# Score banks, dummy matmuls and gate rows in the first attention of a two-layer kernel

## The chip, the cores and the metric

The program runs on one core of one Trainium2 chip. The metric is the device time of one execution in microseconds (us). Five engines run at once and meet through semaphores: TensorE (PE; its weight loads stand as PEld), VectorE (DVE), ScalarE (ACT), GpSimd (POOL), and SyncE (SP), which only issues DMAs here.

## What is computed

Two transformer layers on x of shape (8, 256, 128). Both have adaLN modulation, attention with 16 heads of size 8, and a mixture of experts. The change is in the first attention and around it. For every batch b of 8:

```python
w1 = softmax(einsum('bhts,...', q1, k1) * hs**-0.5)
w2 = softmax(einsum('bhts,...', q2, k2) * hs**-0.5)
wei = w1 - lamb * w2
out = einsum('bhts,bhsd->bhtd', wei, v)     # then layer norm, gamma, beta, (1 - lamb)
```

The result is multiplied by a gate, a row per batch computed from silu(c) @ wmod and kept at least 0.25 away from zero, and added to x. Then come a layer norm, routing over 16 experts (softmax, top 2, the top 128 tokens per expert), the experts, the second attention (with clip and decay) and the second mixture of experts.

## The kernel before

**Scores twice.** The 16 heads times 2 weight sets are 32 score tiles of 256x256 for each batch (two halves of 128 rows, one PSUM bank each). Each is computed twice. The A scores are for the maxima only: DVE reduces the bank to `negmax` (`take_max`, L905). The maxima are split in a high and a low part, turned by TensorE (`turn_max`, L1297), copied by ACT (`copy_max`, L650) and sent by DMA as extra contraction rows into `stack`. The B scores, 18 tiles later (`B_LAG`), have the maximum subtracted in the matmul; ACT takes their exponential into `probs` (`exp_fill`, L631). A and B of one step are four matmuls of 32 rows that run pairwise side by side (`fill`, L1269 and L1273).

**One pass.** `body(b)` is written out for every engine and has eight ticks u of four fills j, so 32 fills for a batch. Around them: the value product of a round of four tiles before the last fill of a tick (`pv`, L1289, 16 matmuls), the turning of a group's result (`turn_pv`, L1305) before the third fill of odd ticks, `turn_max` before a third fill of even ticks (and in tick 7), the q and k projection of the next batch after tick 5 (`project`, L1316), and the v projection at tick 0 (L1328). ACT copies a group's value product out of PSUM (`copy_pv`, L637) at the end of even ticks.

**Banks.** Two for A (`ps_a`), two for B (`ps_b`), two for the value product (`ps_pv`), two for the rest (`ps_m`). So A fill n waits for maximum n-2 and B fill m for exponential m-2.

**Dummy matmuls.** `keep_warm` (L1250) is a bf16 matmul of 512 columns whose result nobody reads. There is one before the first A fill of each tick. Its operand is `spread`, which ACT writes (L712) before `body(0)`.

**Loops.** `run_loop` runs body(-1), `first`, body(0), `aside`, body(1), body(2), then a hardware loop for batches 3 to 6, then body(7) to body(9) with `last` before body(9). The second attention uses it too.

**Gate rows.** `gates` (L868 on) is a chain of 15 small DVE steps before body(0), each waiting for the one before it, counted on `s_set`; POOL then sends the table out (`rows_out`), and TensorE waits for all 20 steps of `s_set` before its body(0) (`before_first`). After the last body come routing on DVE with a top-k chain of 16 `max`/`match_replace` pairs (L1029, L1030), then the masks (L1423) and experts (L1436).

Of the kernel before, what the change touches and what calls it, by code (L numbers as in the profile page):

```python
# [23 lines left out]
W9_STEPS = 19  # L24
EARLY_HIDDEN = 6
B_LAG = 18

# [26 lines left out]
def build(nc, x, early, late, rows, b2, wup, rb2, out):  # L54
    ctx = ExitStack()
    with ctx:
# [16 lines left out]
        ps_a, ps_b, ps_pv, ps_m = banks[0:2], banks[2:4], banks[4:6], banks[6:8]  # L73

# [44 lines left out]
        s_setg = sem("setup_gpsimd")  # L119

# [5 lines left out]
        spare = sb("spare", [128, 64])  # L126
# [329 lines left out]
        def _(gp):  # L456
            gp.memset(zeros[:, :], 0.0).then_inc(s_const, 1)
# [66 lines left out]
            def rows_out():  # L524

                gp.wait_ge(s_set, 20)
                gp.dma_start(rows_d[:, :], tab8[:, :, :].rearrange("b a c -> b (a c)")).then_inc(s_rows_d, 16)

            def rows_in():

                gp.wait_ge(s_rows_d, 16)
                gp.dma_start(tabs[:, :, :, :].rearrange("p b a c -> p (b a c)"),
                             rows_d.rearrange("b x -> (b x)").unsqueeze(0).broadcast_to([128, B * 6 * C])
                             ).then_inc(s_tabs, 16)
                gp.wait_ge(s_late, 16)
                gp.wait_ge(s_b2, 16 * B)
                for b in range(B):
                    ins = gp.tensor_scalar(b2m[:, b, :], b2t[:, :], wl("blocks", b, 1), None, ALU.mult)
                ins.then_inc(s_gs, 1)

            gp.wait_ge(s_xin, 16)
            run_loop(gp, body, rows_in, past=2, first=rows_out)
# [78 lines left out]
        def _(act):  # L621

            act.wait_ge(s_in, 16)
            nc.scalar.activation(silu_t[:, :], we("ct"), ACT.Exp, scale=-1.0).then_inc(s_seta, 1)

# [8 lines left out]
            def copy_pv(b, g):  # L634
                act.wait_ge(s_pv, 8 * b + 2 * g + 2)
                ge(act, s_otr, 4 * b + g - 1)
                nc.scalar.activation(ot[:, g % 2, :], ps_pv[g % 2][:, :], ACT.Copy).then_inc(s_ot, 1)  # L637
# [14 lines left out]
            def body(b):  # L652
                for u in range(8):
                    pb, poff, pr = pv_round(b, u)
# [30 lines left out]
                    if pr % 2 and has(b, poff):  # L685
                        copy_pv(pb, pr // 2)
# [22 lines left out]

            def spreading():  # L710
# [4 lines left out]
            run_loop(act, body, past=2, first=spreading, last=before_last)  # L715
# [6 lines left out]
            nc.scalar.activation(route[:, :], ps_a[1][:, 0:T], ACT.Copy).then_inc(s_rtc, 1)  # L722

# [122 lines left out]
        def _(dve):  # L846
# [20 lines left out]
            def gates():  # L867

                dve.wait_ge(s_setp, 2)
                flat = lambda t: t[:, :, :].rearrange("p a c -> p (a c)")  # L870
                link(nc.vector.tensor_copy(flat(gate8), ps_a[0][0:8, :]))
                link(nc.vector.tensor_scalar(flat(gpos), flat(gate8), 0.0, None, ALU.is_ge))
                link(nc.vector.tensor_scalar(flat(gmax), flat(gate8), 0.25, None, ALU.max))
                link(nc.vector.tensor_tensor(flat(gmax), flat(gmax), flat(gpos), ALU.mult))
                link(nc.vector.tensor_scalar(flat(gate8), flat(gate8), -0.25, None, ALU.min))
                link(nc.vector.tensor_scalar(flat(gpos), flat(gpos), -1.0, 1.0, ALU.mult, ALU.add))
                link(nc.vector.tensor_tensor(flat(gate8), flat(gate8), flat(gpos), ALU.mult))
                link(nc.vector.tensor_tensor(flat(gate8), flat(gate8), flat(gmax), ALU.add))

                dve.wait_ge(s_setp, 4)  # L880
                link(nc.vector.tensor_copy(lam_c[:, 0:1], ps_b[0][:, 0:1]))
                link(nc.vector.tensor_scalar(lam_c[:, 1:2], lam_c[:, 0:1], -1.0, 1.0, ALU.mult, ALU.add))
                link(nc.vector.tensor_copy(flat(gam8), ps_a[1][0:8, :]))
                link(nc.vector.tensor_tensor(tab8[:, 0:2, :], gam8[:, 0:2, :], gate8[:, 0:1, :].broadcast_to([8, 2, C]),
                                             ALU.mult))
                link(nc.vector.tensor_scalar(tab8[:, 0:2, :], tab8[:, 0:2, :], lam_c[0:8, 1:2], None, ALU.mult))
                link(nc.vector.tensor_tensor(tab8[:, 2:4, :], gam8[:, 2:4, :], gate8[:, 1:2, :].broadcast_to([8, 2, C]),
                                             ALU.mult))
                link(nc.vector.tensor_copy(tab8[:, 4:6, :], gate8[:, 2:4, :]))
                assert steps[0] == 20  # L890
# [11 lines left out]
            def take_max(b, u, j):  # L902
# [3 lines left out]
                                        ps_a[j % 2][:, :].rearrange("p (t k) -> p t k", t=NT), AX.X, ALU.max,  # L906
# [72 lines left out]
            run_loop(dve, body, past=2, first=gates, aside=fold)  # L979
# [247 lines left out]
        def _(pe):  # L1227
# [21 lines left out]
            def keep_warm(bank):  # L1249
                mm(bank[:, :], spread[:, 0:128], spread[:, 0:512], start=True, stop=True)  # L1250

            def fill(b, u, j, bb, off, r, jj):

                if has(b, 0):
# [11 lines left out]
                for t in range(NT):  # L1266
                    if has(b, 0):
                        rows_a = slice(32 * j, 32 * j + 32)
                        ins_a = mm(ps_a[j % 2][:, t * T:(t + 1) * T], stack[rows_a, g, 0, w, t * 128:(t + 1) * 128],  # L1269
# [10 lines left out]
            def pv(b, r):  # L1280

                g, w = r // 2, r % 2
                pe.wait_ge(s_exp, 32 * b + 4 * r + 4)
                pe.wait_ge(s_vc, 2 * b + 1 + g // 2)
                if w == 0:
                    ge(pe, s_ot, 4 * b + g - 1)
                for t in range(NT):
                    for j in range(J):
                        ins = mm(ps_pv[g % 2][32 * j:32 * j + 32, w * T:(w + 1) * T], v32[:, t, J * g + j, :],  # L1289
                                 probs[:, r % 2, j, t * T:(t + 1) * T], start=(t == 0), stop=(t == NT - 1))  # L1290
                ins.then_inc(s_pv, 1)
# [28 lines left out]
            def body(b):  # L1320
                for u in range(8):
                    pb, poff, pr = pv_round(b, u)
                    for j in range(4):
                        bb, off, r, jj = b_step(b, u, j)
                        if u == 0 and j == 0 and has(b, 0):
# [11 lines left out]
                        if j == 3 and has(b, poff):  # L1337
                            pv(pb, pr)
# [75 lines left out]
            ins.then_inc(s_rt, 1)  # L1414
            pe.wait_ge(s_ge, 16)
# [235 lines left out]
```

## Time and profile before

| | us |
|---|---|
| median of 3 runs | 838.42 (837.47 to 848.2) |
| the profiled execution | 830.06 |
| its span | 828.3 |

The page gives busy time by engine, the same in 40 slices of the span, the granted TensorE clock by slice (9 is full), the chain of work that ended last, and groups of equal instructions with the idle time before them. The rows are in the section ahead of the prediction.

### The profile page before, as it was taken

Reading aid. Unit: us, or ns where it says so; the run is one execution under the profiler, and the core shown is the slowest. Engines: PE = TensorE matmul, PEld = TensorE weight load, DVE = VectorE, ACT = ScalarE, POOL = GpSimd, SP = SyncE. Lnnn points to the kernel's source line nnn. Section 1 sums busy time; section 2 is a strip of 40 time slices with the busy share of each in tenths; the row PEclk is TensorE's granted clock in tenths of the full one; section 3 lists DMA queues with packets and bytes.
Section 4 is the critical chain, followed back from the end, with each engine's and each line's share of the span. In section 5 each row is a group of like instructions: output and inputs, shape, how many; then the busy total and the mean of one; then the engine's idle time right before and its main releaser. Section 6 shows DMA issues by size and latency. Waiting matters only on the chain.

```text
span 828.3 us, 17060 instructions
## 1 busy us (share of the span) xinstructions
PE 702.0 (85%) x5377; PEld 477.7 (58%) x5408; DVE 537.7 (65%) x1278; ACT 488.8 (59%) x1052; POOL 281.4 (34%) x450
## 2 busy tenths in 40 slices
PE   6688988888898899891866899898889878999996
PEld 4354545555554554340765566565556567989895
DVE  3765777777777773048555978888888813653445
ACT  1245766766766674451014888899889966253431
POOL 1300032230413213120465677777777810000000
PEclk9666999999999995586886989999999998999999
DMA  7432112211211210000001210121012000000000
GB/s 283 137 101 59 42 45 56 52 42 41 62 40 43 60 44 2 0 1 0 1 10 42 51 40 21 46 51 38 23 41 51 2 1 1 8 8 13 6 7 14
DMA packets 17050, 32.81 MB, mean 40 GB/s; under 512 B 4498, under 2 KB 9787, under 8 KB 16484
## 3 DMA queue, kind: packets, MB, share of 16 engines
q1 hardware_dynamic: 16820, 28.95, 13.0%
q0 software_dynamic: 176, 3.17, 1.0%
q8 instruction: 30, 0.49, 0.2%
q14 instruction: 24, 0.20, 0.1%
HBM read 8.95 MB, written 1.07 MB: 12 GB/s over the span
## 4 chain that ended last, share of the span: by engine, by line
PE 61%; DVE 13%; ACT 12%; issue 9%; POOL 3%; DMA 1%; DVEq 1%; ACTq 1%; SPq 0%; POOLq 0%
PE bank L1269 11%; PE bank L1289 9%; PE bank L1585 8%; PE bank L1532 5%; PE bank L1460 4%; ACT prob L742 3%; PE bank L1471 3%; DVE negmax L905 2%; PE bank L1450 2%; PE bank L1297 2%; ACT hid L799 2%; PE bank L1373 2%; PE bank L1316 2%; DVE negmax L1097 2%; PE bank L1305 2%
## 5 line engine op out<-in xcount | busy, mean ns | idle before, releaser
L905 DVE TENSOR_REDUCE negmax<-bank 128x2 f32<-128x512 f32 x256 | 170.8, 688 | 78.6 <-PE bank L1269 75.4
L631 ACT ACTIVATE probs<-bank 128x512 f32<-128x512 f32 x256 | 149.4, 601 | 105.8 <-PE bank L1273 105.4
L579 POOL TENSOR_TENSOR dec<-clip,w_late 128x512 f32<-128x512 f32 x128 | 138.9, 1091 | 50.3 <-DVE clip L1090 45.2
L1269 PE MATMUL bank<-stack 32*128 32x256 f32 x512 | 123.5, 351 | 25.1 <-DVE negmax L905 15.1
L1273 PE MATMUL bank<-stack 32*128 32x256 f32 x512 | 124.6, 352 | 3.4 <-ACT probs L631 3.4
L742 ACT ACTIVATE prob<-dec,negmax 128x256 f32<-128x256 f32 x256 | 116.6, 510 | 17.3 <-DVE negmax L1097 15.9
L1269 PEld LDWEIGHTS bank<-stack 32*128 32x128 f32 x512 | 75.7, 201 | 87.3 <-DVE negmax L905 44.1
L1090 DVE TENSOR_SCALAR clip<-bank 128x512 f32<-128x512 f32 x128 | 87.1, 681 | 31.1 <-PE bank L1450 29.4
L1460 PE MATMUL bank<-w_early,prob 128*128 128x128 f32 x512 | 86.9, 294 | 15.3 <-ACT prob L742 14.9
L799 ACT ACTIVATE hid<-bank,w_late 128x256 f32<-128x256 f32 x144 | 57.3, 473 | 70.1 <-PE bank L1532 70.0
L1097 DVE TENSOR_REDUCE negmax<-dec 128x2 f32<-128x512 f32 x128 | 86.2, 674 | 0.0
L1289 PE MATMUL bank<-probs,v 128*32 128x256 f32 x1024 | 78.2, 429 | 3.5 <-ACT probs L631 3.4
L751 ACT ACTIVATE probt<-bank 128x512 f32<-128x512 f32 x128 | 75.8, 592 | 8.8 <-PE bank L1460 8.6
L1273 PEld LDWEIGHTS bank<-stack 32*128 32x128 f32 x512 | 75.3, 200 | 9.2 <-ACT probs L631 5.5
L1460 PEld LDWEIGHTS bank<-w_early,prob 128*128 128x128 f32 x512 | 55.5, 144 | 36.0 <-ACT prob L742 23.7
L1450 PE MATMUL bank<-stack 32*128 32x256 f32 x256 | 65.8, 340 | 5.6 <-DVE clip L1090 2.9
L1532 PE MATMUL bank<-h4s,w1s 128*128 128x256 f32 x432 | 63.8, 297 | 5.3 <-ACT hid L799 4.7
L1585 PE MATMUL bank<-w_late,hid 128*128 128x128 f32 x576 | 67.2, 275 | 0.9 <-ACT hid L799 0.9
L1585 PEld LDWEIGHTS bank<-w_late,hid 128*128 128x128 f32 x576 | 65.6, 191 | 1.4 <-ACT hid L799 1.1
L1532 PEld LDWEIGHTS bank<-h4s,w1s 128*128 128x128 f32 x432 | 55.5, 193 | 12.3 <-ACT hid L799 10.4
L1450 PEld LDWEIGHTS bank<-stack 32*128 32x128 f32 x256 | 39.0, 192 | 33.9 <-issue 20.7
L376 POOL TENSOR_TENSOR spare<-half 128x1 f32<-128x1 f32 x46 | 8.9, 192 | 141.2 <-PE bank L1588 87.7
(227 smaller groups left out, 959.4 us busy)
## 6 DMA issues: line engine op xcount, KB each, us to landing
stack<-hl SPq DMA_DIRECT2D x96, 128.0 KB
stack<-hl SPq DMA_DIRECT2D x128, 64.0 KB, 2.1
w_late<-in_late SPq DMA_DIRECT2D x1, 3379.0 KB, 14.6
tabs<-table_rows POOLq DMA_DIRECT2D x1, 3072.0 KB, 11.4
w_early<-in_early SPq DMA_DIRECT2D x1, 1160.0 KB, 5.3
x_all<-in_x SPq DMA_DIRECT2D x1, 1024.0 KB, 7.3
out<-x_all SPq DMA_DIRECT2D x8, 128.0 KB, 1.9
stack<-zeros SPq DMA_DIRECT2D x32, 16.0 KB
```

The source lines that it names most:

```text
L579: gp.tensor_tensor(dec[:, u % 4, :], clip[:, u % 2, :], wl("decay"), ALU.mult).then_inc(c_mul, 1)
L631: nc.scalar.activation(probs[:, r % 2, j, :], ps_b[j % 2][:, :], ACT.Exp, scale=SCALE0).then_inc(s_exp, 1)
L742: ins = nc.scalar.activation(prob1[:, h % 2, t * T:(t + 1) * T], dec[:, h % 4, t * T:(t + 1) * T], ACT.Exp, bias=negmax1[:, h % 4, t:t + 1])
L905: nc.vector.tensor_reduce(negmax[:, u // 2, u % 2, :, j], ps_a[j % 2][:, :].rearrange("p (t k) -> p t k", t=NT), AX.X, ALU.max, negate=Tru ...
L1097: nc.vector.tensor_reduce(negmax1[:, h % 4, :], dec[:, h % 4, :].rearrange("p (t k) -> p t k", t=NT), AX.X, ALU.max, negate=True).then_inc ...
L1269: ins_a = mm(ps_a[j % 2][:, t * T:(t + 1) * T], stack[rows_a, g, 0, w, t * 128:(t + 1) * 128], stack[rows_a, g, 1, w, :], start=True, stop ...
L1273: ins_b = mm(ps_b[jj % 2][:, t * T:(t + 1) * T], stack[rows_b, gb, 1, wb, t * 128:(t + 1) * 128], stack[rows_b, gb, 0, wb, :], start=True, ...
L1289: ins = mm(ps_pv[g % 2][32 * j:32 * j + 32, w * T:(w + 1) * T], v32[:, t, J * g + j, :], probs[:, r % 2, j, t * T:(t + 1) * T], start=(t = ...
L1450: ins = mm(ps_a[h % 2][:, t * T:(t + 1) * T], stack1[rows_j, g, 0, t * 128:(t + 1) * 128], stack1[rows_j, g, 1, :], start=True, stop=True)
L1460: ins = nc.tensor.transpose(ps_b[h % 2][:, k * T + t * 128:k * T + (t + 1) * 128], prob1[:, h % 2, t * T + k * 128:t * T + (k + 1) * 128], ...
L1532: ins = mm(ps_b[(i + f2) % 2][:, k * T:(k + 1) * T], w1s[:, wp, cols], h4s[:, i, xp, :], start=(wp + xp == 0), stop=(wp == 1))
L1585: mm(o, hid[:, i, f, t * 128:(t + 1) * 128], wl("w2b", f * C, C), start=(f % 2 == 0), stop=(f % 2 == 1 and f >= 2))
```

## The change

- The A scores get a third bank (`ps_s`: banks 0, 1, 4). Fill n now waits for maximum n-3.
- The value product has one bank (`ps_o`: bank 5). `pv` is cut in halves: t=0 before the last fill of a tick, t=1 before the first fill of the next tick. `copy_pv` moves from the end of an even tick to the next, odd tick, after its first exponential; `pv` of the next group waits for it.
- `keep_warm` reads `dummy`, which POOL sets at the start. There is one of 256 columns before every fill with A and B, two of 512 before every fill with A alone (the first 18), one of 512 before every fill with B alone (the last 18).
- 56 dummy matmuls of 512 columns stand after the turning of the routing table, while DVE does the top-k.
- `run_loop` has no hardware loop any more: all passes are straight code, in both attentions, on all engines.
- ACT copies `gate8`, `gam8` and `lam_c` out of PSUM. TensorE waits for these copies (`s_rowc`) and for `dummy`, not for the gate chain; the other 12 steps are four parts in ticks 0 to 3 of DVE's body(0). `rows_out` follows POOL's body(0). `spread` is written by ACT after the routing table is copied.

```diff
+        ps_s, ps_o = [banks[0], banks[1], banks[4]], banks[5]
...
-            with eng.Fori(1 + past, B - 1) as b:
-                body(b)
-            for b in range(B - 1, B + past):
+            for b in range(1 + past, B + past):
...
+            gp.memset(dummy[:, :], 1.0).then_inc(s_dum, 1)
...
             def rows_in():
+                rows_out()
...
+            act.wait_ge(s_setp, 2)
+            nc.scalar.activation(gate8[:, :, :].rearrange("p a c -> p (a c)"), ps_a[0][0:8, :],
+                                 ACT.Copy).then_inc(s_rowc, 1)
...
                         if has(b, off):
                             exp_fill(bb, r, jj)
+                        if j == 0 and qr % 2 and has(b, qoff):
+                            copy_pv(qb, qr // 2)
...
-                    if pr % 2 and has(b, poff):
-                        copy_pv(pb, pr // 2)
...
-            run_loop(act, body, past=2, first=spreading, last=before_last)
+            run_loop(act, body, past=2, first=rows_copied, last=before_last)
...
+            spreading()
...
-                link(nc.vector.tensor_copy(flat(gate8), ps_a[0][0:8, :]))
...
+            def gates(part):
+
+                if part == 0:
+                    dve.wait_ge(s_rowc, 3)
...
+                    if b == 0 and u < 4:
+                        gates(u)
...
-                    ge(pe, s_a_max, n - 1)
-                    if j == 0:
-                        keep_warm(ps_a[j % 2])
+                    ge(pe, s_a_max, n - 2)
+                    if has(b, off):
+                        keep_warm(ps_s[n % 3], WARM)
+                    else:
+                        for _ in range(2):
+                            keep_warm(ps_s[n % 3], 512)
+                elif has(b, off):
+                    if u == 0 and j == 0:
+                        pe.wait_ge(s_a_max, 32 * B)
+                    keep_warm(ps_s[j % 2], 512)
...
-            def pv(b, r):
+            def pv(b, r, t):
...
-                if w == 0:
-                    ge(pe, s_ot, 4 * b + g - 1)
...
+                    if w == 0:
+                        ge(pe, s_ot, 4 * b + g)
...
+                        if j == 0 and has(b, qoff):
+                            pv(qb, qr, 1)
...
-                            pv(pb, pr)
+                            pv(pb, pr, 0)
...
-                pe.wait_ge(s_set, 20)
-                pe.wait_ge(s_gs, 1)
+                pe.wait_ge(s_rowc, 3)
+                pe.wait_ge(s_dum, 1)
...
+            for _ in range(TOPK_WARM):
+                keep_warm(ps_m[0], 512)
```

## Rows read from the trace of the kernel before

**Rows 1.** The page: granted clock by slice, and the maxima's group (busy us, mean ns, idle).
```profile
PEclk9666999999999995586886989999999998999999
...
L905 DVE TENSOR_REDUCE negmax<-bank 128x2 f32<-128x512 f32 x256 | 170.8, 688 | 78.6 <-PE bank L1269 75.4
```
**Rows 2.** Chain that ended last in order of time: start us, us, what.
```profile
54.21 2.44 PE bank L1316 x8
...
94.57 1.92 PE bank L1316 x8
...
174.88 1.00 PE bank L1289 x16
...
201.70 1.93 PE bank L1316 x8
...
237.32 1.92 PE bank L1316 x8
...
274.34 1.93 PE bank L1316 x8
...
318.04 1.86 PE bank L1289 x16
...
329.64 1.86 PE bank L1289 x16
```
**Rows 3.** Busy time by stretch: start:end, us, engines, granted clock, DMA share, GB/s.
```profile
27.90:55.20 27.30, 21.97 (x97) 13.44 (x100) 18.23 (x39) 5.35 (x10) 7.71 (x16) 0.50 0.42 148
...
311.20:341.90 30.70, 27.46 (x164) 14.27 (x157) 6.75 (x22) 14.85 (x30) 7.51 (x12) 0.50 0.01 2
...
379.50:400.00 20.50, 5.84 (x27) 5.02 (x28) 15.45 (x48) 0.42 (x1) 0.00 (x0) 0.50 0.00 0
```
**Rows 4.** TensorE's groups in one steady pass, 166.07 to 201.70: busy, mean ns, idle before.
```profile
L1269 PE MATMUL bank<-stack 32*128 32x256 f32 x64 | 14.7, 326 | 3.3 <-DVE negmax L905 1.8 <-issue 0.8
L1289 PE MATMUL bank<-probs,v 128*32 128x256 f32 x128 | 8.6, 385 | 0.4 <-ACT probs L631 0.4
...
L1297 PE MATMUL bank<-w_early,mhl 128*8 128x128 f32 x16 | 2.4, 272 | 1.0 <-ACT vs L676 1.0
```
**Rows 5.** Weight loads in order of time, around a dummy between two fills.
```profile
180.80 0.18 PEld L1269 LDWEIGHTS bank<-stack 32*128 32x128 f32 x1 [0.41 <-DVE negmax L905]
...
181.23 0.10 PEld L1250 LDWEIGHTS bank<-spread 128*128 128x128 bf16 x1
181.55 0.18 PEld L1269 LDWEIGHTS bank<-stack 32*128 32x128 f32 x1 [0.23 <-issue]
```
**Rows 6.** All engines in order of time, two fills of a steady pass.
```profile
206.97 0.18 PEld L1269 LDWEIGHTS bank<-stack 32*128 32x128 f32 x1 [0.41 <-DVE negmax L905]
...
207.45 0.44 PE L1311 MATMUL bank<-w_early,xn 128*128 128x128 f32 x2
...
208.03 0.18 PEld L1269 LDWEIGHTS bank<-stack 32*128 32x128 f32 x1 [0.32 <-issue]
...
208.03 0.59 ACT L637 ACTIVATE ot<-bank 128x512 f32<-128x512 f32 x1
```
**Rows 7.** All engines in order of time, the gate chain and what follows it.
```profile
19.73 5.13 PE L1358 MATMUL bank<-ones 128*128 128x512 f32 x10
...
21.91 0.41 DVE L872 TENSOR_SCALAR gpos<-gate 8x512 f32<-8x512 f32 x1
...
28.21 0.28 DVE L889 COPY tab<-gate 8x256 f32<-8x256 f32 x1
28.55 0.93 PEld L1328 LDWEIGHTS bank<-w_early,ht 128*128 128x128 f32 x4 [4.52 <-DVE tab L889]
```
**Rows 8.** The same view, dummies of the first pass's second and fifth tick.
```profile
33.36 0.10 PEld L1250 LDWEIGHTS bank<-spread 128*128 128x128 bf16 x1 [0.49 <-DVE negmax L905]
...
44.67 0.10 PEld L1250 LDWEIGHTS bank<-spread 128*128 128x128 bf16 x1
```
**Rows 9.** TensorE in order of time, the first masks after the top-k.
```profile
393.63 1.87 PE L1423 MATMUL bank<-selb,spread 128*128 128x256 bf16 x8 [17.49 <-DVE sel L1033]
```

More of the change, by code:

```diff
@@ L24 @@
 W9_STEPS = 19
+SET_STEPS = 17
 EARLY_HIDDEN = 6
 B_LAG = 18
+WARM = 256
+TOPK_WARM = 56
 EARLY = [("ct", 2 * B), ("wmod0", 6 * C), ("wmod1", 6 * C), ("wqk0", 4 * C), ("wv0", C), ("ident", 128)]
@@ L119, in build @@
         s_setg = sem("setup_gpsimd")
+        s_rowc = sem("gate_rows_copied")
+        s_dum = sem("dummy_set")
         spread = sb("spread", [128, 128 * F0], BF16)
@@ L125, in build @@
         eps_c = sb("eps_c", [128, NT])
-        spare = sb("spare", [128, 64])
+        spare = sb("spare", [128, 256])
+        dummy = sb("idle_rows", [128, 512], BF16)
         vs = sb("vs", [128, NT, H, HS])
@@ L541, in _ @@
             gp.wait_ge(s_xin, 16)
-            run_loop(gp, body, rows_in, past=2, first=rows_out)
+            run_loop(gp, body, rows_in, past=2)
             def experts0(b, i, last=False):
@@ L636, in copy_pv @@
                 ge(act, s_otr, 4 * b + g - 1)
-                nc.scalar.activation(ot[:, g % 2, :], ps_pv[g % 2][:, :], ACT.Copy).then_inc(s_ot, 1)
+                nc.scalar.activation(ot[:, g % 2, :], ps_o[:, :], ACT.Copy).then_inc(s_ot, 1)
             def copy_turned(b, g):
@@ L708, in before_last, with rows_copied @@
                     gelu(n)
+            def rows_copied():
+                act.wait_ge(s_setp, 4)
+                nc.scalar.activation(gam8[:, :, :].rearrange("p a c -> p (a c)"), ps_a[1][0:8, :],
+                                     ACT.Copy).then_inc(s_rowc, 1)
+                nc.scalar.activation(lam_c[:, 0:1], ps_b[0][:, 0:1], ACT.Copy).then_inc(s_rowc, 1)
             def spreading():
@@ L866, in _ @@
             link(nc.vector.tensor_scalar(mod_c[:, 1::2, :], mods[:, 1::2, :], 1.0, None, ALU.add))
-            def gates():
-                dve.wait_ge(s_setp, 2)
-                flat = lambda t: t[:, :, :].rearrange("p a c -> p (a c)")
-                link(nc.vector.tensor_copy(flat(gate8), ps_a[0][0:8, :]))
[L872 to L890, printed above, removed]
@@ L978, in _ @@
             dve.wait_ge(s_xin, 16)
-            run_loop(dve, body, past=2, first=gates, aside=fold)
+            run_loop(dve, body, past=2, aside=fold)
             steps[0] = 0
@@ L1247, in _, with keep_warm @@
             pe.wait_ge(s_set, 5)
-            def keep_warm(bank):
-                mm(bank[:, :], spread[:, 0:128], spread[:, 0:512], start=True, stop=True)
+            def keep_warm(bank, n):
+                mm(bank[:, 0:n], dummy[:, 0:128], dummy[:, 0:n], start=True, stop=True)
             def fill(b, u, j, bb, off, r, jj):
@@ L1268, in fill @@
                         rows_a = slice(32 * j, 32 * j + 32)
-                        ins_a = mm(ps_a[j % 2][:, t * T:(t + 1) * T], stack[rows_a, g, 0, w, t * 128:(t + 1) * 128],
+                        ins_a = mm(ps_s[n % 3][:, t * T:(t + 1) * T], stack[rows_a, g, 0, w, t * 128:(t + 1) * 128],
                                    stack[rows_a, g, 1, w, :], start=True, stop=True)
@@ L1278, in fill @@
                     ins_b.then_inc(s_b_full, 1)
-            def pv(b, r):
+            def pv(b, r, t):
                 g, w = r // 2, r % 2
-                pe.wait_ge(s_exp, 32 * b + 4 * r + 4)
-                pe.wait_ge(s_vc, 2 * b + 1 + g // 2)
-                if w == 0:
-                    ge(pe, s_ot, 4 * b + g - 1)
[L1287 to L1291, printed above, removed]
+                if t == 0:
+                    pe.wait_ge(s_exp, 32 * b + 4 * r + 4)
+                    pe.wait_ge(s_vc, 2 * b + 1 + g // 2)
+                    if w == 0:
+                        ge(pe, s_ot, 4 * b + g)
+                for j in range(J):
+                    ins = mm(ps_o[32 * j:32 * j + 32, w * T:(w + 1) * T], v32[:, t, J * g + j, :],
+                             probs[:, r % 2, j, t * T:(t + 1) * T], start=(t == 0), stop=(t == NT - 1))
+                if t == NT - 1:
+                    ins.then_inc(s_pv, 1)
             def turn_max(b, g, it):
```

26 lines of the change are left out of this document (23 added, 3 removed).

## Prediction

> **What bounds the kernel now.** I read the page first for the engines and the clock. TensorE is the busiest engine, and its granted clock dips at the start, in slices 16 to 20 and early in the second attention [rows 1]. The chain in order of time gives the length of a pass of the first attention: from projection to projection (L1316) the first full one takes 40.36 us, the undisturbed one from 201.70 takes 35.62, the one from 237.32 takes 37.02, and the six from 54.21 to 274.34 take 220.1 [rows 2]. The stretches show why they differ. The clock is at 0.50 (1.2 GHz) for 27.3 us of the first pass, for 30.7 us of the tail and for 20.5 us around the masks [rows 3]; there are shorter dips in the slices between. What half clock costs stands in the chain: the value product of a round takes 1.00 us at full clock and 1.86 in the tail [rows 2].
>
> Last I read who waits inside a steady pass. TensorE stands before L1269 for 3.3 us, before L1289 for 0.4 and before L1297 for 1.0; the 0.8 "issue" of these are dummies whose matmul the trace lacks, so 3.9 us of 35.6 are waits [rows 4]. DVE waits far more for TensorE (78.6 us before L905 in all) than TensorE for DVE [rows 1, 4]. So TensorE's own instructions, in order, set the pass: 35.6 - 3.9 = 31.7 us of work. A third bank can take at most what is left of the 3.9; a dummy is paid in full wherever TensorE did not wait.
>
> **Head.** TensorE ends its warm-up at 24.86 and starts the v projection at 28.55, held by the last gate step [rows 7]. Now it waits for ACT's copies, which need only matmuls done long before. That is 3.7 us earlier. If the stack's DMAs, which do not move, come last instead, it is less, down to 0; I take 3.7.
>
> **First pass.** The steps from 21.91 to 28.49 take 6.6 us [rows 7]; without the two copies about 5.7 stay on DVE, 1.4 in each of four ticks. A tick there took (44.67 - 33.36) / 3 = 3.8 us [rows 8]. DVE now needs four maxima of 0.69 [rows 1], 1.4 of gates and about 0.4 for the rest: 4.6. TensorE needs four fills of 0.43 and eight dummies. A dummy of 512 columns costs 181.55 - 181.23 = 0.32 after a fill of 32 rows [rows 5], and after full-array work 0.21: the matmuls before it end by the model at 207.89, the next load overlaps such an end by 0.07 everywhere in the view, and it comes at 208.03, because its weight load is hidden [rows 6]. Four times (0.43 + 0.32 + 0.21) is 3.8, with a turning 4.4. So a tick takes about 4.5, four ticks cost +2.8. The second half of the pass ran at half clock [rows 3]; at full clock it gives back about 2.2 (0.5 of it the projection, 2.44 against 1.93 [rows 2]). Net +0.6, between -3 and +4.
>
> **Steady passes.** Old dummies: eight, half of them after a fill: 4 x 0.32 + 4 x 0.21 = 2.1 us. New: 32 of 256 columns. Half the columns take 0.107 less, so 0.21 after a fill and 0.11 after full-array work. Before 24 of the 32 fills stands a half product, a turning or a projection: 24 x 0.11 + 8 x 0.21 = 4.3. That adds 2.2. Cutting the value product in halves makes TensorE start and drain it twice: 1.00 us for four sets of side by side matmuls, 0.55 for two, eight times 0.1 = +0.8.
>
> Waits: those for the second-last maximum go. The wait before L1297 for ACT's v copy stays (0.8). After the projection ACT copies q and k between exponentials as before, and B still has two banks: 0.7 stays. A new one comes. In the trace the copy of a group (L637) starts 1.06 us after a fill's weight load and ends at 1.65 [rows 6]. It used to follow the last fill of an even tick, two fills ahead of `turn_pv`. Now it follows the first fill of the odd tick, and `turn_pv` stands one fill later: TensorE reaches it after 0.43 + 0.21 + 0.43 = 1.1 us and waits 0.6, three times a pass, and 0.1 in tick 7, where `turn_max` lies between. Behind it queue the third fill, the half product, and so DVE and ACT. That is 1.9 us. `pv` of the next group finds its only bank copied out, three fills later: nothing.
>
> Sum: 31.7 + 2.2 + 0.8 + 0.8 + 0.7 + 1.9 = 38.1 us a pass, where all six run at full clock. Six make 228.6 against 220.1: +8.5. From below: all waits go, 34.7 a pass, -12. From above: every dummy costs 0.21 and the waits stay as they are beside the new one, about 41, +26. I take the sum, since each term has a row of the same instruction. The seventh pass has no projection and had some half clock: -0.5.
>
> The Trainium skill (TensorE: Matmul & The Clock Gate, Back-to-back issue gap) puts an isolated matmul at full clock at its columns over 2.4 GHz plus 2.5 ns. By that the new dummies would cost 3.5 us a pass and the old 1.7, so +1.8 in place of +2.2, 2.4 us less over six passes. The row of 0.32 after a fill disagrees, and it decides.
>
> **Tail.** The last 18 fills have B alone, at half clock; a tick takes (329.64 - 318.04) / 2 = 5.8 us [rows 2, 3]. At full clock: four fills 1.7, four dummies of 512 columns 1.0, two halves 1.1, a turning 0.6 (16 matmuls in 2.4 make 0.6 for four [rows 4]) and a wait of 0.5 in odd ticks: 4.9, even ticks 3.8. Four and a half ticks save 6, the end of the pass and the first expert matmuls 1 more: -7, between -3 and -10.
>
> **Top-k.** TensorE stands idle for 17.49 us before the masks [rows 9], and they and the first experts run at half clock until 400.0 [rows 3]. 56 dummies take 56 x 0.213 = 12.0 us at full clock, all within that idle time, which leaves over 5 us idle before the masks. The clock may fall again in these; then nothing is won. Masks and experts at full clock would save about 3 over 6.4 us. I take -1.5, from -3 to 0. `spread`, one instruction of ACT, lies in the same time.
>
> **Straight code and DMAs.** The register and branch instructions of the loop go in both attentions. I take -1.2 for the second attention (-2 to 0). In the first I count nothing. The broadcast of the table moves later, to where the next maxima's rows go out: 0, up to +2. The Trainium skill (Runtime: NRT & Kernel Launch, Instruction fetch mechanics) says that straight code is fetched ahead and that a taken branch can stall. Passes 1 and 2 are straight code already and show no such stall, so this part is not a loss either way.
>
> **Sum.** -3.7 + 0.6 + 8.5 - 0.5 - 7 - 1.5 - 1.2 = -4.8 us on the profiled execution of 830.06 us: 825.3. The median of the runs shown is 8.4 higher, so 833.6 there. What makes the runs longer than the profiled one is likely more half clock, and the dummies should take part of that; I allow 3.6 for it: 830.
>
> **Rivals.**
> - *The waits go and the dummies hide.* If the extra fill of lead lets TensorE keep ahead so that dummies fall into waits, and the copy is there in time, a pass takes 35 to 36.5 and the time is 811 to 821, say 816. For it: the dummy stands after the wait for the maximum and before that for the exponential. Against it: only 3.9 us of waits a pass. 0.31.
> - *The clock stays low in places*, although dummies are there. Then the first pass, passes 1 and 6 and the tail give nothing back (about 2 + 6 + 7) and dummies cost double there: 847. For it: the tail's dummies are one in four matmuls only. Against: passes at full clock had one per tick. 0.12.
> - *The top-k dummies run at half clock*: 23.9 us, 6.4 beyond the idle 17.49, masks late: 838. Before them TensorE is busy without a gap, so I give 0.07.
> - *Slower.* The new wait for the copy in front of `turn_pv` grows, since ACT's exponentials wait in turn for TensorE: one mechanism, four places a pass. It decides when a pass takes 42.3 us, 4.2 above my sum; then the time is over 855, about 858. Three waits of 0.6 would have to become 2.0. 0.08.
>
> **Chances and range.** My own case, 822 to 840, has 0.42. Two per cent, about what a measurement of this kernel can tell from no change, are 16.8 us: faster below 821.6, slower above 855.2. Faster 0.33 (the first rival and the edge of mine), slower 0.08, within 0.59. The range leaves out the last rival, the worst of the clock's and the best of the first: 812 to 846.
>
> **What would show it.** L1328's first start near 24.9; clock at full in the first attention and tail; distance of L1316 groups 38 us, and not 36; the wait before L1305 0.6 us in odd ticks, on ACT L637's line; nearly none of TensorE on DVE; a tail tick of 4.4; the masks at full clock or not. It is wrong if a pass is under 37 (dummies hidden) or a dip of the clock is still there.

## The result: 9 to 11 per cent slower, and where the clock went

| | before | changed |
|---|---|---|
| median, us | 837.94 (835.77 to 848.2) | 932.47 (908.99 to 979.5) |
| ratio (95% interval) | | 1.0893 (1.0699 to 1.1086) |
| profiled execution, us | 830.06 | 908.99 |
| its span and mean granted clock | 828.3, 0.908 | 907.2, 0.875 |

I had said 830 us, with 812 to 846 as range. The medians differ by 11 per cent, the ratio says 9. The runs of one kernel scatter by 10 to 90 us here, and the median of the kernel before lies between 834 and 841 us on the chips used. The ratios leave disturbed runs out; the medians don't, so I name the fastest runs beside them where the two tell different things.

The page of the changed kernel: TensorE's busy time, its row and the granted clock by slice (one slice is 22.7 us).

```profile
PE 815.7 (90%) x5685; PEld 519.0 (57%) x5692; DVE 540.9 (60%) x1275; ACT 497.0 (55%) x1055; POOL 282.9 (31%) x451
...
PE   6999999999999999998978688999988978999996
...
PEclk9999989555599557996799878999999997999999
```

Against [rows 1], the dip at the start is gone, and a new one fills slices 8 to 11 and 14 to 15. TensorE's own row stays at 9 through it: by that row nothing happens there.

The chain that ended last, in order of time, of the changed kernel: the projections, as in [rows 2].

```profile
51.40 1.92 PE bank L1343 x8
...
90.88 1.92 PE bank L1343 x8
...
132.06 3.30 PE bank L1343 x8
...
180.70 3.71 PE bank L1343 x8
...
243.38 3.71 PE bank L1343 x8
...
285.52 1.92 PE bank L1343 x8
...
345.71 3.71 PE bank L1343 x8
```

The distances are the passes: 39.48, 41.18, 48.64, 62.68, 42.14 and 60.19 us, 294.3 together against 220.1. The same instructions take 39.5 or 62.7 us, and the projection itself 1.92 or 3.71. Busy time by stretch (columns as in [rows 3]):

```profile
51.40:90.88 39.48, 36.56 (x335) 19.76 (x335) 25.89 (x50) 24.70 (x48) 3.98 (x10) 1.00 0.33 105
...
128.00:133.90 5.90, 5.90 (x27) 3.65 (x28) 1.80 (x5) 1.71 (x4) 0.00 (x0) 0.50 0.01 3
...
162.00:185.00 23.00, 22.75 (x120) 11.39 (x118) 8.52 (x17) 7.95 (x16) 0.42 (x2) 0.50 0.08 20
...
180.70:243.38 62.68, 61.31 (x337) 30.28 (x337) 28.16 (x63) 25.71 (x49) 9.24 (x18) 0.53 0.12 28
...
189.40:247.40 58.00, 57.11 (x304) 28.38 (x308) 25.11 (x59) 23.13 (x44) 9.24 (x18) 0.50 0.13 30
```

TensorE's instruction counts in the passes from 51.40 and from 180.70 are alike (335 and 337); the granted clock is 1.00 in one and 0.53 in the other. From 189.40 TensorE runs at 1.2 GHz for 58.00 us, and it is busy for 57.11 of them. The clock had fallen first at 128.00, for 5.9 us, and again at 162.00, for 23. Up to 128.00 it had been full since the projection at 51.40, through the same instructions.

The account, by starts of instructions in both traces (of a fill, its last weight load; last A fill at 320.00 and 396.25, last B fill at 343.33 and 419.81, end of TensorE's work at 376.14 and 455.55, first mask at 393.63 and 472.99):

| stretch | before, us | changed, us | difference | predicted |
|---|---|---|---|---|
| start to first projection | 54.21 | 51.40 | -2.8 | -3.1 |
| six passes | 220.1 | 294.3 | +74.2 | +8.5 |
| to the last A fill | 45.7 | 50.5 | +4.9 | -0.5 |
| the B fills alone | 23.3 | 23.6 | +0.2 | -7, with the next row |
| to the end of TensorE's work before the top-k | 32.8 | 35.7 | +2.9 | |
| top-k, to the first mask | 17.5 | 17.4 | 0.0 | |
| masks to the end | 434.7 | 434.2 | -0.5 | -2.7, top-k with it |

### The profile page after: what moved, and what is told of

Same layout as the page of the kernel before. It is cut to its first block, busy times and chain, and to the rows that moved or that the text cites. A ratio compares the mean times of both kernels' runs of the same rounds, so it can differ in the third digit from the quotient of the medians.

```text
span 907.2 us, 16431 instructions
## 1 busy us (share of the span) xinstructions
PE 815.7 (90%) x5685; PEld 519.0 (57%) x5692; DVE 540.9 (60%) x1275; ACT 497.0 (55%) x1055; POOL 282.9 (31%) x451
## 4 chain that ended last, share of the span: by engine, by line
PE 65%; ACT 12%; DVE 11%; issue 8%; POOL 3%; DMA 1%; ACTq 0%; DVEq 0%; POOLq 0%
PE bank L1295 11%; PE bank L1315 10%; PE bank L1617 7%; PE bank L1269 5%; PE bank L1564 5%; PE bank L1492 4%; ACT prob L759 3%; PE bank L1332 3%; PE bank L1343 3%; PE bank L1503 2%; PE bank L1403 2%; PE bank L1482 2%; PE bank L1324 2%; ACT ot L647 2%; ACT hid L816 2%
## 5 line engine op out<-in xcount | busy, mean ns | idle before, releaser
L922 DVE TENSOR_REDUCE negmax<-bank 128x2 f32<-128x512 f32 x256 | 174.2, 691 | 152.3 <-PE bank L1295 151.4
L641 ACT ACTIVATE probs<-bank 128x512 f32<-128x512 f32 x256 | 153.4, 600 | 176.7 <-PE bank L1299 174.9
L1299 PE MATMUL bank<-stack 32*128 32x256 f32 x512 | 148.4, 374 | 1.3 <-DVE negmax L922 0.5
L1295 PE MATMUL bank<-stack 32*128 32x256 f32 x512 | 147.5, 372 | 0.2 <-ACT probs L641 0.2
L1295 PEld LDWEIGHTS bank<-stack 32*128 32x128 f32 x512 | 88.9, 216 | 51.6 <-issue 34.3
L1269 PE MATMUL bank<-idle_rows 128*128 128x256 bf16 (+1 forms) x341 | 103.7, 337 | 1.4 <-DVE negmax L922 1.1
L1315 PE MATMUL bank<-probs,v 128*32 128x256 f32 x1024 | 99.2, 467 | 3.5 <-ACT probs L641 3.4
L1299 PEld LDWEIGHTS bank<-stack 32*128 32x128 f32 x512 | 89.4, 217 | 5.0 <-issue 3.6
L1269 PEld LDWEIGHTS bank<-idle_rows 128*128 128x128 bf16 x348 | 33.9, 101 | 85.0 <-issue 44.3
L1492 PEld LDWEIGHTS bank<-w_early,prob 128*128 128x128 f32 x512 | 55.5, 144 | 35.5 <-ACT prob L759 23.1
L1482 PE MATMUL bank<-stack 32*128 32x256 f32 x256 | 65.9, 340 | 5.6 <-DVE clip L1109 2.9
L1564 PE MATMUL bank<-h4s,w1s 128*128 128x256 f32 x432 | 65.9, 303 | 4.4 <-ACT hid L816 3.9
L1564 PEld LDWEIGHTS bank<-h4s,w1s 128*128 128x128 f32 x432 | 57.5, 200 | 11.3 <-ACT hid L816 9.2
```

Of the source, the lines that this page charges most:

```text
L641: nc.scalar.activation(probs[:, r % 2, j, :], ps_b[j % 2][:, :], ACT.Exp, scale=SCALE0).then_inc(s_exp, 1)
L922: nc.vector.tensor_reduce(negmax[:, u // 2, u % 2, :, j], ps_s[n % 3][:, :].rearrange("p (t k) -> p t k", t=NT), AX.X, ALU.max, negate=Tru ...
L1269: mm(bank[:, 0:n], dummy[:, 0:128], dummy[:, 0:n], start=True, stop=True)
L1295: ins_a = mm(ps_s[n % 3][:, t * T:(t + 1) * T], stack[rows_a, g, 0, w, t * 128:(t + 1) * 128], stack[rows_a, g, 1, w, :], start=True, stop ...
L1299: ins_b = mm(ps_b[jj % 2][:, t * T:(t + 1) * T], stack[rows_b, gb, 1, wb, t * 128:(t + 1) * 128], stack[rows_b, gb, 0, wb, :], start=True, ...
L1315: ins = mm(ps_o[32 * j:32 * j + 32, w * T:(w + 1) * T], v32[:, t, J * g + j, :], probs[:, r % 2, j, t * T:(t + 1) * T], start=(t == 0), st ...
```

## Who lets the clock fall: experiments

**Theories.** The clock could fall through the many short dummies (D), their operand (O; `dummy` is all ones, `spread` an identity spread out), the halves of the value product, or TensorE's wait in front of `turn_pv`. That wait is as the prediction had it. All engines in order of time, at one `turn_pv` at full clock:

```profile
68.80 0.60 ACT L641 ACTIVATE probs<-bank 128x512 f32<-128x512 f32 x1 [0.62 <-PE bank L1299]
...
69.30 0.59 ACT L647 ACTIVATE ot<-bank 128x512 f32<-128x512 f32 x1
69.78 0.60 ACT L641 ACTIVATE probs<-bank 128x512 f32<-128x512 f32 x1
...
70.03 0.63 PE L1332 MATMUL bank<-w_early,ot 128*128 128x128 f32 x4 [0.65 <-ACT ot L647]
70.39 0.10 PEld L1269 LDWEIGHTS bank<-idle_rows 128*128 128x128 bf16 x1
```

ScalarE takes the exponential, then the copy; TensorE stands for 0.65 us and turns the group right behind the copy.

**Dummies and operand.** First the changed kernel with the dummies of the kernel before:

```diff
-                    if has(b, off):
-                        keep_warm(ps_s[n % 3], WARM)
-                    else:
-                        for _ in range(2):
-                            keep_warm(ps_s[n % 3], 512)
-                elif has(b, off):
-                    ...
-                    keep_warm(ps_s[j % 2], 512)
+                    if j == 0:
+                        keep_warm(ps_s[n % 3], 512)
```

> The changed kernel, but with the dummies as before: one of 512 columns before the first A fill of a tick, none in the tail. Everything else of the change stays (third bank, halves, straight code, gate rows, top-k dummies). Theory D (the many dummies are what makes the granted clock fall for long stretches in the steady passes): passes near 36 to 38 us without long half-clock stretches, time 825 to 845. Theory P (the halved value product with one bank brings the low clock, whatever the dummies): passes of 60 us stay, time over 890.

Measured: 942.13 us (888.76 to 974.77). The profiled run, of 938.71, has passes up to 56.9 and a mean clock of 0.788. Even the fastest run, at 0.853, is 57 us over the fastest of the kernel before (832). Theory D falls as the sole cause: without the new dummies the clock falls too.

```diff
-                mm(bank[:, 0:n], dummy[:, 0:128], dummy[:, 0:n], start=True, stop=True)
+                mm(bank[:, 0:n], spread[:, 0:128], spread[:, 0:n], start=True, stop=True)
```

> The changed kernel, but the dummies read spread (an identity, mostly zeros; written by ACT at the start again) and not the tile of ones. Theory O (the operand of ones, with every cell of the array working, lowers the clock): no long half-clock stretches, passes of 39.5 us throughout, time 840 to 855. Theories D and P: as the changed kernel, 910 to 980.

Measured: 928.96 us (909.69 to 933.87), as the changed kernel, whose fastest run is 908.99. O falls.

**Halves.** The whole product before the last fill again, all else as changed:

```diff
-                        if j == 0 and has(b, qoff):
-                            pv(qb, qr, 1)
...
                             pv(pb, pr, 0)
+                            pv(pb, pr, 1)
```

> The changed kernel with both halves of the value product before the last fill of a tick, still in one bank and copied at the place of the change. Theory D and O: long half-clock stretches stay, time 900 to 970. Theory P: they go, passes of about 39 us, time 840 to 855.

Measured: 891.68 us, ratio 1.0682 (1.0605 to 1.076), between both theories. By the medians the halves cost 41 us (932 against 892), of which the prediction's 0.1 us each explains five; by the fastest runs it is 24 (909 against 885), and the intervals of the two ratios overlap. How much is theirs stays open; most of the loss is there without them. Next the other way round: the new dummies (both ends too) alone in the kernel before.

```diff
-                    if j == 0:
-                        keep_warm(ps_a[j % 2])
+                    if has(b, off):
+                        keep_warm(ps_a[j % 2], 256)
+                    else:
+                        for _ in range(2):
+                            keep_warm(ps_a[j % 2], 512)
```

> The kernel before with only the dummies of the change in the first attention (256 columns before every fill with A and B, two of 512 before A alone, one of 512 before B alone, operand of ones); two banks, whole value products, loops. Theory D or O: long half-clock stretches as in the changed kernel, time 890 to 960. Theory P: clock stays, passes about 38 us, time 835 to 850.

Measured: 863.97 us, ratio 1.0316 (1.0236 to 1.0396), again between both. Its one pass wholly at full clock takes 38.0, 2.4 more than before; others dip to half clock, from 136.80 to 156.40 for 19.6 us on end.

**Longer dummies.** `WARM = 512` for 256 in the changed kernel.

> The changed kernel with dummies of 512 columns in place of 256 before every fill with A and B. Theory S (the clock falls where matmuls stream few columns between weight loads and switches, whatever the page's busy share says; longer dummies feed the array more densely): the half-clock stretches of the steady passes go, a pass takes 39.5 + 32 x 0.107 = 43 us, time 855 to 875, so faster than the changed kernel in spite of 27 us more dummy work. Theory L (dummies only cost time and can't hold the clock): time 930 to 990.

Measured: 872.53 us, ratio 1.0425 (1.0215 to 1.0636): about 40 us faster than the changed kernel by ratios and fastest runs, 60 by the medians, though every pass has more to do. Busy time over nearly two steady passes of it, columns as in [rows 3]:

```profile
150.00:234.00 84.00, 76.77 (x655) 38.57 (x665) 55.08 (x123) 49.94 (x97) 18.53 (x36) 1.00 0.18 42
```

Four passes in a row take 42.8 at full clock. In this kernel the clock stays up in the steady passes with 512 columns before every fill, and with 256 it doesn't.

**The product's bank and its copy.** The changed kernel with old dummies and whole products (both edits above together), which leaves the third bank and the late copy:

> The changed kernel with the dummies as before and the value product whole, so of the steady pass's changes the third score bank, the single product bank and the later copy remain. Theory S with the halves as the thinning part: clock mostly held, passes of 36 to 38 us, time 835 to 860, far below the 942 of the run that differs only in the halves. Theory B (the third bank or the wait for the copy is what lets the clock fall): time 890 and over.

Measured: 892.62 us, ratio 1.0676 (1.0409 to 1.0944). By the medians the halves cost 50 here (942 against 893), by the fastest runs 3 (889 against 885), so among old dummies no cost of theirs is shown. It is still 54 over the kernel before. Two controls have neither: the kernel before with its loops written out (and the scratch tile `spare` widened), and that with the change's two ends (gate rows, end dummies, top-k dummies).

```diff
-            with eng.Fori(1 + past, B - 1) as b:
-                body(b)
-            for b in range(B - 1, B + past):
+            for b in range(1 + past, B + past):
```

> The kernel before with nothing changed but the hardware loops of run_loop written out. Every theory about banks and dummies: 832 to 840, the same as before or 1 to 5 us less. Theory C (straight code shifts or starves the engines and is itself the loss): 850 and over.

> The steady passes as before (two score banks, two product banks, whole products, copy at the end of the even tick, one dummy of 512 a tick), and from the change the gate rows, the dummies at both ends (A alone, B alone), the top-k dummies and the straight code. Theory S: the steady clock is as before, head and tail run at full clock, time 815 to 830, faster than both kernels. Theory L: no gain from the ends, 835 to 850.

Measured: 846.94 (822.85 to 848.82) and 843.43 us, the latter with a ratio of 0.9986 (0.9896 to 1.0075). Of the first, three runs lie at 846 to 849. Straight code makes a steady pass 34.8 for 35.6 us; the time doesn't show it. What is left is the copy. Two kernels differ in it alone. In the kernel of 893 us it goes back to the end of even ticks. In the straight kernel it alone moves to the odd tick, by this edit:

```diff
+                        if j == 0 and qr % 2 and has(b, qoff):
+                            copy_pv(qb, qr // 2)
...
-                    if pr % 2 and has(b, poff):
-                        copy_pv(pb, pr // 2)
```

> As the run with three score banks, one product bank, whole products and old dummies (892.6), but the copy of the product goes back to the end of the even tick. Theory W (the late copy makes TensorE wait 0.78 us before turn_pv four times a pass, and this gap is what thins the steady pass below what holds the clock): the gap goes, a pass takes 35 to 36 us at full clock with few half-clock stretches, time 832 to 850. Theory B (the third bank itself, with fills closer together and longer gaps elsewhere): stays at 880 to 900.

> The kernel before as straight code, with the product copied after the first exponential of the odd tick and nothing else. Theory W: 0.6 to 0.8 us wait before turn_pv in odd ticks, a pass of 37 to 38 us at full clock, half-clock stretches in the steady passes, time 870 to 900. Theory B: only the waits, so 8 x 2.5 = 20 us at most, 845 to 865, clock held as in the straight kernel.

Measured: 813.09 us with the third bank and the copy in its old place, ratio 0.9603 (0.9509 to 0.9697), which beats both kernels; 898.89 us (889.85 to 909.28) with the late copy alone. One ScalarE instruction of 0.59 us, moved by one exponential, costs 80 and 52 us (81 and 67 by the fastest runs). Busy time in a steady pass of the kernel of 813 us, columns as in [rows 3]:

```profile
156.41:190.27 33.86, 31.47 (x313) 18.16 (x313) 26.68 (x63) 24.51 (x49) 9.20 (x18) 1.00 0.22 52
```

The same of the kernel of 899 us:

```profile
189.50:237.53 48.03, 42.83 (x315) 23.05 (x313) 27.27 (x63) 24.93 (x49) 9.28 (x18) 0.68 0.15 36
```

And TensorE's group for `turn_pv` in that pass (columns as in [rows 4]):

```profile
L1303 PE MATMUL bank<-w_early,ot 128*128 128x128 f32 x16 | 3.6, 365 | 3.0 <-ACT ot L635 3.0
```

The group waits 3.0 us in a pass of 48.0; the other 10 over a pass of 34.8 go with a clock of 0.68.

**The wait or the place?** The late copy does two things: TensorE waits, and ScalarE's order changes. First the changed kernel with whole products and the old place of the copy, then the late copy with `turn_pv` one fill later as well.

> The changed kernel with the value product whole again and the copy of a group's product back at the end of even ticks; third bank, 256-column dummies before every fill, the dummies at both ends and all else as in the change. Theory (the wait in front of turn_pv is what lets the granted clock fall): without the late copy the steady passes stay mostly at full clock and take about 36 us (33.9 of the kernel with the old dummies and the copy in its old place, plus 2.2 for the dummies), so 820 to 835 us, against 892 with the late copy. Rival (the short dummies before every fill are enough to let the clock fall): 860 or more, with half clock in most of the steady passes.

Measured: 825.39 us, ratio 1.0005 (0.9897 to 1.0113), passes of 36.3 at full clock, as the theory said. It is the third pair that differs in the copy alone: 892 against 825. So once the wait is gone, the new dummies, those at both ends among them, cost 12 us (813 to 825). With the wait they change nothing (893 and 892).

```diff
-                        if j == 2 and u % 2 and has(b, 0 if u == 7 else -1):
+                        if j == 3 and u % 2 and has(b, 0 if u == 7 else -1):
                             turn_pv(b if u == 7 else b - 1, (u + 1) // 2 % 4, b)
```

> The kernel before as straight code with the copy of a group's product moved into the odd tick (as in the kernel of 899 us), and in odd ticks the turning of the group and the copy of what is turned moved one fill later, so that the copy has a whole fill more before TensorE asks for it. Theory (TensorE's wait of 0.6 to 0.8 us in front of turn_pv is the cause): the wait goes, the passes take 35 us and the time is 840 to 855, as with the copy in its old place (847). Rival (the copy's place on ScalarE is the cause, because it delays an exponential, and with it the B fills): 880 to 900 with half clock in the steady passes as before.

Measured: 860.7 us, ratio 1.0318 (1.0225 to 1.041). This is between both readings: the turning now stands right in front of a value product, and fills wait instead. TensorE waits for DVE before fills for 3.7 us a pass, and in the straight kernel for 1.5. So I made the wait alone, with ScalarE's order untouched, in the straight kernel and in the one of 825 us:

```diff
                         if j == 2 and u % 2 and has(b, 0 if u == 7 else -1):
+                            wb_, woff, wr, wj = b_step(b, u, 0)
+                            if has(b, woff):
+                                pe.wait_ge(s_exp, 32 * wb_ + 4 * wr + wj + 1)
```

> The kernel before as straight code (847 us) with ScalarE's copy of a group's product in its old place; the only edit is that TensorE, before turn_pv, also waits for ScalarE's exponential of that tick's first fill. ScalarE executes that exponential and the copy back to back, so this ends when the late copy ends in the kernel of 899 us: TensorE gets the same wait of 0.6 to 0.8 us, and ScalarE's order is untouched. Theory (the wait in front of turn_pv lets the clock fall): 885 to 905, with half clock in most steady passes. Rival (the copy's place in ScalarE's order does it): 840 to 855, passes near 35 to 36.

> The same edit (TensorE waits for the exponential of the tick's first fill before turn_pv) in the kernel of 825 us, which has the third bank, whole products, the copy in its old place and a 256-column dummy before every fill. Theory (wait): about 890, as with the late copy. Rival (place of the copy): 825 to 838, passes of 36.3 plus the waits at full clock.

Measured: 833.22 us (820.3 to 853.01), ratio 1.0007 (0.9673 to 1.034), nothing lost, where the theory had 885 to 905; and 890.47 us (866.03 to 901.69), 65 lost by the medians and 48 by the fastest runs (866 against 818). The wait came out shorter than with the late copy: 1.2 us a pass, not 3.0. So last the straight kernel with a longer one (`b_step(b, u, 1)` in the line above):

> As the kernel whose TensorE also waits for the exponential of the tick's first fill before turn_pv (833 us; the wait measured 0.45 us, less than the 0.78 to 1.00 with the late copy), but it waits for the exponential of the second fill, 0.6 us later: a wait of about 1.05 us four times a pass, with ScalarE's order as before. Theory (the length of the wait in front of turn_pv decides in the kernel with the old dummies too): 880 to 900, with half clock in most steady passes. Rival (there the copy's place in ScalarE's order does it): only the longer waits are paid, 0.6 us four times over seven passes or 17 us at full clock, so 845 to 862.

Measured: 896.29 us (892.4 to 903.72), all four runs as with the late copy. `turn_pv`'s group in a steady pass of the straight kernel with the shorter added wait, and the stretch:

```profile
L1303 PE MATMUL bank<-w_early,ot 128*128 128x128 f32 x16 | 2.6, 287 | 1.3 <-ACT probs L629 1.2
```

```profile
166.60:202.30 35.70, 31.76 (x314) 18.15 (x312) 26.99 (x63) 24.51 (x49) 9.26 (x18) 1.00 0.21 49
```

The same two views with the longer one:

```profile
L1303 PE MATMUL bank<-w_early,ot 128*128 128x128 f32 x16 | 3.1, 324 | 3.3 <-ACT probs L629 3.3
```

```profile
198.18:244.12 45.94, 38.98 (x309) 21.97 (x313) 27.18 (x63) 24.71 (x49) 9.30 (x18) 0.76 0.16 38
```

TensorE waits 2 us more in front of `turn_pv`, and the pass is 10 us longer, at a clock of 0.76. So the wait by itself is enough to do it, whoever makes it, and how long it may be depends on what stands around it. Whether the copy's place adds something of its own stays open: in the kernel of 861 us the wait was gone and 14 us over the straight kernel stayed, 33 by the fastest runs, but there fills waited longer.

**Looking for a better version.** Three kernels: the third bank with 512 columns before every fill, two dummies of 512 a tick in the kernel with the ends, and end dummies on the kernel of 813 us.

> The changed kernel with dummies of 512 columns before every fill, whole products and the copy at the end of the even tick. Theories S and W: clock held throughout the steady passes, a pass of 39 to 40 us instead of 42.8 with halves and the late copy, time 840 to 858. If the third bank thins the pass by itself, half-clock stretches return, 870 or more.

> A version meant to beat both: steady passes as before but with two dummies of 512 columns a tick (before the first and third fill), three before fills with A alone, one before B alone, gate rows as in the change, 72 dummies in the top-k. Theory S: the clock is held in steady passes, tail and masks; a pass takes 36 to 36.5 us; time 812 to 828. Theory L (dummies only cost): 845 or more.

> The best version so far (third bank, one bank for the whole value product, copy in its old place, old dummies; 813 us) with the change's dummies where A or B stands alone: two of 512 columns before each of the first 18 fills, one of 512 before each of the last 18. If they hold the clock up at both ends: the first pass loses about 3 us of dummies and gains its half clock back, the tail gains 3 to 7, so 805 to 812. Rival: they cost as much as they give (as they did without the third bank, 843 against 847): 811 to 818.

Measured: 845.72 us, ratio 1.0112 (1.0053 to 1.017), every steady pass at full clock and 39.2 long; 834.03 us, 0.9958 (0.9914 to 1.0003); 824.07 us (805.42 to 831.86). None beats 813: what dummies hold of the clock they cost again. The last one's fastest run equals the fastest of the kernel of 813 us (both 805). With 512 columns before every fill the clock is held with and without the late copy and the halves, and these two then cost 3.6 us a pass (42.8 against 39.2): that is what they cost as work and waits alone.

## Why the prediction was wrong

**The step that failed** is the condition in the sum of the steady pass: "38.1 us a pass, where all six run at full clock". In the sum it was taken as certain: the passes before ran mostly at full clock with one dummy a tick, so I took more dummies and a busier TensorE as at least as safe. The pass itself was nearly right: 39.5 at full clock. Six of these are 237, which is 17 of the lost 74 us; the other 57 are half clock. What the runs showed in its place: the wait in front of `turn_pv`, which the sum has as 1.9 us a pass, itself lets the clock fall. Without the late copy 892 us become 825; with the added wait as the only edit 847 us become 896.

**Terms of the pass at full clock**, against TensorE's groups of the changed kernel from 51.40 to 90.88:

```profile
L1299 PE MATMUL bank<-stack 32*128 32x256 f32 x64 | 15.9, 328 | 0.0
...
L1315 PE MATMUL bank<-probs,v 128*32 128x256 f32 x128 | 10.2, 391 | 0.4 <-ACT probs L641 0.4
...
L1332 PE MATMUL bank<-w_early,ot 128*128 128x128 f32 x16 | 2.5, 279 | 2.2 <-ACT ot L647 2.2
...
L1324 PE MATMUL bank<-w_early,mhl 128*8 128x128 f32 x16 | 2.4, 273 | 0.3 <-ACT vs L688 0.3
```

The new wait was 1.9 and is 2.2. The waits that were to stay, 0.8 and 0.7, are 0.3 and 0.4. Waits of the fills went, as said. Work was short: TensorE is busy for 36.6 us of this pass (the stretch from 51.40), where the sum had 34.7 (31.7 + 2.2 + 0.8). Most of it is the price of a dummy. I had 0.11 for 256 columns behind a half product, by a row behind full-array work. The chain of the changed kernel in order of time has a dummy behind a half product and one behind a turning:

```profile
66.31 0.57 PE bank L1315 x8
66.88 0.21 PE bank L1269
...
70.03 0.63 PE bank L1332 x4
70.66 0.11 PE bank L1269
```

The row holds behind the turning. Behind the 16 half products of a pass a dummy costs 0.21, some 1.6 us more in all. The passes of the kernels with old and new dummies, without the late copy, are 33.9 and 36.3: +2.4 where I had +2.2, but this is luck. TensorE's busy time in them grows by 4.1 (31.5 to 35.5), and 1.6 us of waits go. Halves +0.8: 39.5 less 36.3 less some 2.1 of wait is 1.1. The third bank gives 34.8 - 33.9 = 0.9 a pass, and straight code, for which I counted nothing, 0.8.

**Head and first pass.** The v projection starts at 24.82 for 28.55, 3.7 earlier, as in the sum; the first pass took 0.9 longer where I had 0.6.

**Seventh pass.** I gave it -0.5 and didn't say what the new dummies, the halves and the wait add there. It took 4.9 longer.

**Tail.** -7 was wrong: +3. The fills of B alone took 23.6 us against 23.3. Their first two ticks, at full clock, take 9.7 us where the sum had 8.7 and the kernel before 11.6 at half clock. Ahead of them TensorE waits 0.5 us for DVE's last maximum, by the change's new wait in front of the first dummy of B alone; the sum had no such wait. Then the clock falls and stays at half for 17.1 us, into the first expert matmuls. The stretches, columns as in [rows 3]:

```profile
385.00:414.70 29.70, 27.47 (x219) 14.03 (x225) 10.42 (x29) 17.98 (x34) 7.56 (x12) 1.00 0.01 2
414.70:431.80 17.10, 14.34 (x54) 5.52 (x55) 1.53 (x7) 6.84 (x12) 4.44 (x7) 0.50 0.00 0
```

**Top-k.** TensorE in order of time, the top-k dummies and the first masks:

```profile
455.55 12.03 PE L1269 MATMUL bank<-idle_rows 128*128 128x512 bf16 x54
...
472.99 1.87 PE L1455 MATMUL bank<-selb,spread 128*128 128x256 bf16 x8 [5.41 <-DVE sel L1052]
```

The stretch of the masks, columns as in [rows 3]:

```profile
472.90:480.00 7.10, 6.48 (x31) 5.67 (x32) 2.50 (x5) 0.42 (x1) 0.00 (x0) 0.53 0.01 2
```

The dummies take the 12.0 us said, and the "over 5 us idle" behind them are 5.41, after which the masks run at half clock again. The case "then nothing is won" holds, 1.5 us off. From the masks to the end only 0.5 us were won, so of the 1.2 for straight code in the second attention at most that much came.

**The rivals.** "The clock stays low in places" (0.12) is what came, but in the wrong place and at a fraction of its price: I let it give back nothing where the clock was low before, and never let it take passes that were at full clock. "Slower" (0.08) named the right wait, `turn_pv` behind the copy, with a pass of 42.3 as the point of decision. Its mechanism was wrong: the wait didn't grow from 0.6 to 2.0, it stayed at 0.7 at most (in the pass of 62.7 it is 0.7 in all), and the passes grew to 62.7. The two rivals had to be taken together: the wait of the one sets off the clock of the other. "The waits go and the dummies hide" (0.31) is nearly what the kernel of 825 us does, without the late copy: 36.3 a pass. "The top-k dummies run at half clock" (0.07) didn't come. The range wasn't built for this result. A steady pass at half clock costs about 23 us more than one at full clock, and there are six.

**What the pages had.** The gap rule of the Trainium skill (TensorE: Matmul & The Clock Gate, Back-to-back issue gap) gave +1.8 for the dummies where the row of 0.32 gave +2.2. TensorE's busy time grew by 4.1, so both were too low, and the row was nearer. The same page of the Trainium skill (A second HAM failure mode: psum-queue depth-cycling) says that frequent short idle times between groups of matmuls can make the clock go back and forth. The traces agree in part: three or four added waits a pass, the longest 0.4 to 1.0 us in each kernel, do it here, yet the kernel before has at least six in a steady pass at full clock (3.9 us in all, the longest 1.0). It was the rule that spoke against this change, and I had not weighed it.

## What to carry to other kernels

Where TensorE runs small matmuls with weight loads between them and the granted clock already dips, as here, price each edit that adds a wait of TensorE with the clock in it: a pass at half clock times the passes, not the length of the wait. Look at what a moved copy on another engine makes TensorE wait for, even where it is 0.6 us, and keep consumers at least as many steps behind it as before. A busy row of 9 says nothing of the clock; read the granted clock beside it.

## What the hardware showed that I had not expected

- Half clock lasts through work without a gap: 58.00 us with TensorE busy for 57.11, on instructions that had run at full clock from 51.40 to 128.00. What ends it no run here isolates.
- The sum of TensorE's waits doesn't decide. A pass of before has 3.9 us of them at full clock [rows 4], one of the changed kernel 2.9, most of it in four waits of up to 0.7 (2.2 together). Why these let the clock fall and those don't stays open.
- The step is sharp. 1.2 us a pass in front of `turn_pv` cost nothing among the old dummies (833 us beside 839) and 3.3 us some 50 (70 by the fastest runs); among the 256-column dummies 1.2 us cost 65 (825 to 890; 48 by the fastest runs).
- More matmuls are no shield by themselves: with 32 dummies of 256 columns a pass the changed kernel is at half clock for 58 us on end, with eight of 512 its clock falls too (0.853 in the fastest run), with 32 of 512 its steady passes have none.
- A dummy's price depends on what stands in front of it: 256 columns cost 0.21 us behind a half product and 0.11 behind a turning.
